# A graph layer and a product-key expert layer: a reordered opening, and layer norm sums moved to ScalarE

**Profiler page.** One profiled execution on the slowest core, in us unless ns is written; L12 is line 12 of the kernel. 1 busy time (PEld: TensorE's weight loads), 2 busy tenths in 40 slices (PEclk: granted clock), 3 DMA queues, 4 the chain that ended last, 5 costly groups with the idle time before them and its releaser, 6 DMA issues.

```text
span 481.2 us, 10708 instructions
## 1 busy us (share of the span) xinstructions
PE 415.9 (86%) x2640; PEld 283.9 (59%) x2640; DVE 450.4 (94%) x3171; ACT 343.6 (71%) x557; POOL 282.0 (59%) x592
## 2 busy tenths in 40 slices
PE   0659999899999999999999999999999999995712
PEld 0449567556765667566756676567656675663201
DVE  5846889999999999999999999999999999999983
ACT  1745666787888779877987788878887798735432
POOL 3831233557656765567656765676557765566462
PEclk9989999999999999999999999999999999999865
DMA  8967613443245423542355325532454241000001
GB/s 275 410 242 253 238 38 129 165 164 116 77 160 177 143 63 146 177 166 75 112 175 176 99 78 176 174 129 65 161 176 150 62 164 33 13 12 3 11 12 33
DMA packets 20332, 62.92 MB, mean 131 GB/s; under 512 B 2299, under 2 KB 16686, under 8 KB 16686
## 3 DMA queue, kind: packets, MB, share of 16 engines
q1 hardware_dynamic: 20270, 62.24, 37.2%
HBM read 55.42 MB, written 3.41 MB: 122 GB/s over the span
## 4 chain that ended last, share of the span: by engine, by line
DVE 40%; POOL 35%; issue 11%; PE 8%; ACT 3%; DMA 1%; POOLq 1%; SPq 0%; DVEq 0%; ACTq 0%
DVE rest L753 8%; DVE s L758 8%; POOL cand L339 7%; DVE s L748 6%; DVE rem L778 5%; POOL prob L367 3%; POOL below L348 3%; POOL mask L422 3%; POOL x2t_lo L409 3%; DVE top L773 3%; POOL sel L376 2%; POOL rstd L401 2%; POOL out_sb L415 2%; PE sim_ps L978 2%; DVE rem L786 2%
## 5 line engine op out<-in xcount | busy, mean ns | idle before, releaser
L937 PE MATMUL agg_ps<-hi,mask 128*128 128x257 f16 x676 | 153.8, 274 | 0.0
L936 PE MATMUL agg_ps<-lo,mask 128*128 128x256 f16 x650 | 146.6, 274 | 5.0 <-DVE lo L674 3.3
L753 DVE MATCH_REPLACE8 rest<-s,sim_sb 128x128 f32<-128x128 f32 x416 | 125.4, 426 | 0.0
L758 DVE MAX8 s<-rest 128x8 f32<-128x128 f32 x416 | 105.5, 432 | 0.0
L748 DVE MAX8 s<-sim_sb 128x8 f32<-128x128 f32 x416 | 104.6, 424 | 0.0
L539 ACT ACTIVATE sim_sb<-sim_ps,wsim_scale 128x512 f32<-128x512 f32 x104 | 70.9, 682 | 38.9 <-PE sim_ps L978 38.9
L753 DVE MATCH_VALUE_LOAD rest<-s,sim_sb 128x8 f32 x416 | 93.2, 229 | 0.0
L978 PE MATMUL sim_ps<-wsim_hi,x2t_hi 128*128 128x512 f16 x208 | 80.2, 386 | 3.3 <-POOL x2t_lo L409 3.3
L978 PE MATMUL sim_ps<-wsim_lo,x2t_hi 128*128 128x512 f16 x208 | 79.9, 384 | 0.0
L978 PE MATMUL sim_ps<-wsim_hi,x2t_lo 128*128 128x512 f16 x208 | 79.8, 384 | 0.0
L937 PEld LDWEIGHTS agg_ps<-hi,mask 128*128 128x128 f16 x676 | 68.1, 101 | 8.6 <-issue 0.5
(11 more groups left out here) (115 smaller groups left out, 811.3 us busy)
## 6 DMA issues: line engine op xcount, KB each, us to landing
raw<-in_adj_t SPq DMA_DIRECT2D x26, 1664.0 KB, 7.0
xs_cur<-xs SPq DMA_DIRECT2D x26, 128.0 KB, 6.9
x_cur<-in_x SPq DMA_DIRECT2D x25, 128.0 KB, 6.7
out_x<-out_sb SPq DMA_DIRECT2D x25, 128.0 KB, 6.2
xs<-in_x SPq DMA_DIRECT2D x3, 768.0 KB, 8.9
x<-in_wq_t SPq DMA_DIRECT2D x1, 2048.0 KB, 14.8
x<-in_keys_t SPq DMA_DIRECT2D x1, 1024.0 KB, 16.7
xs<-in_x SPq DMA_DIRECT2D x1, 896.0 KB, 7.2
```

The source lines that it names most:

```text
L753: done[k] = signal(dve.match_replace(rest[:, k], best[k][:, 0:8], sim_sb[:, b, q], TAKEN), sb_)
L758: last = dve.max(best[k][:, 8:16], rest[:, k])
L936: pe.matmul(agg_ps[b][:, 0:D], mask[:, b, c], lo[:, c], start=False, stop=False)
L937: mm = pe.matmul(agg_ps[b][:, 0:D + 1], mask[:, b, c], hi[:, c, 0:D + 1], start=(c == 0), stop=(c == T - 1))
```

**Timings so far.**

| what | before |
|---|---|
| median of 3 runs (us) | 482.45 (481.09 to 482.51) |
| profiled execution: its time, its span (us) | 482.98, 481.2 |
| VectorE busy | 450.4 us, 94% |
| TensorE busy | 415.9 us, 86% |
| ScalarE, GpSimd busy | 343.6 us, 282.0 us |
| mean granted TensorE clock | 0.967 of full speed |
| masks made by VectorE (L651, L652), three tiles | 4.5 us + 1.7 us busy |
| `bn_stats` of the second layer norm (L830), 26 times | 14.6 us busy |
| `bn_aggr` of the second layer norm (L834), 26 times | 8.5 us busy |

**Computes.**

```python
def layernorm(x): return (x - mean(x)) / sqrt(var(x) + 1e-5)

def gnn(x, adj):                      # x 3327 x 256, adj 3327 x 3327 of 0 and 1
    mask = (adj > 0)
    agg = mask @ x / maximum(sum(mask, 1), 1)
    both = concatenate([x @ W_self + b_self, agg @ W_nb + b_nb])
    return relu(both @ W_comb + b_comb)

def ffn(x):
    q = (x @ W_q)                     # 2 halves, 8 heads, 128
    sim = einsum(q, keys)             # 2 x 8 rows of 128 scores for each x
    sx, sy = top16(sim[0]), top16(sim[1])
    scores, pk = top16(all sums of sx and sy)     # of 256, per head
    h = gelu(x @ down_embed[pk]) * softmax(scores)
    return sum(h * up_embed[pk])      # over 8 heads, 16 experts

x = x + gnn(layernorm(x), adj)
x = x + ffn(layernorm(x))
```

**Patch.** x is loaded and normalised in five groups and not four, and the folded weights are loaded and folded in quarters. The products of tile 0 are put in another order, with folding between them, and tile 0's own part of the combination is made apart from its neighbours' part. Masks of tiles 1, 2 and 3 are made by GpSimd, as is the split of the bias. In each tile the sum for the mean comes from the accumulator of the ReLU on ScalarE, and the sum of squares from an added ScalarE pass over x1; VectorE does neither `bn_stats` nor `bn_aggr` on it. The products with the low part of x2 come last in each group of scores, the transposes of x2 stand behind 18 of 26 chunks of neighbour sums and not 14, and VectorE's wait for earlier results stands later in `take`.

```diff
-    GROUPS = [(T * g // 4, T * (g + 1) // 4) for g in range(4)]
+    GROUPS = [(0, 4), (4, 10), (10, 16), (16, 22), (22, T)]
+    BY_ACT = (0, 1, 3)
+    CH = 13
...
+            def load_first_raw():
+                sp.dma_start(raw[:, 0, 0:CH], adj_t[0][:, 0:CH]).then_inc(raw_first, 16)
+                sp.dma_start(raw[:, 0, CH:T], adj_t[0][:, CH:T]).then_inc(raw_loaded[0], 16)
+            def load_quarter(g):
+                q = slice(4 * g, 4 * g + 4)
+                sp.dma_start(wq_in[:, q], wq_t[:, q]).then_inc(fold_in[g], 16)
+                sp.dma_start(keys_in[:, q], keys_t[:, q]).then_inc(fold_in[g], 16)
...
+            load_x(4)
+            load_first_raw()
+            load_quarter(0)
+            load_quarter(1)
+            load_quarter(2)
+            load_quarter(3)
...
+            def split_bias():
+                pool.wait_ge(cvec_ready, 1)
+                pool.tensor_scalar(cpart[:, 0], cvec[:, 0], 1.0, None, ALU.mult).then_inc(cpart_step, 1)
+                for n in range(2):
+                    pool.wait_ge(cpart_step, 2 * n + 1)
+                    pool.tensor_tensor(cvec[:, n + 1], cvec[:, n], cpart[:, n], ALU.subtract).then_inc(cpart_step, 1)
+                    pool.wait_ge(cpart_step, 2 * n + 2)
+                    pool.tensor_scalar(cpart[:, n + 1], cvec[:, n + 1], 1.0, None, ALU.mult).then_inc(cpart_step, 1)
...
+            def whole_mask(t, b):
+                pool.wait_ge(raw_loaded[b], loads(t, b))
+                if t > 1:
+                    pool.wait_ge(agg_done, t - 1)
+                pool.tensor_scalar(mask[:, b, 0:CA], raw[:, b, 0:CA], 1.0, 0.0, ALU.min, ALU.max).then_inc(mask_act, 1)
+                pool.tensor_scalar(mask[:, b, CA:T], raw[:, b, CA:T], 1.0, 0.0, ALU.min, ALU.max).then_inc(mask_rest, 1)
...
+            def mean_of(t):
+                at_least(pool, rstd_ready, t)
+                pool.wait_ge(r1_ready, t + 1)
+                pool.tensor_scalar(neg_mean[:], r1_sum[:], -1.0 / D, mv[:, t, 0:1], ALU.mult,
+                                   ALU.subtract).then_inc(mean_ready, 1)
             def rstd_of(t):
-                at_least(pool, x2_ready, t)
-                pool.wait_ge(mv_ready, t + 1)
-                pool.tensor_scalar(veps[:], mvb[:, 1:2], EPS, UP ** -2, ALU.add, ALU.mult).then_inc(veps_step, 1)
+                pool.wait_ge(squares_ready, t + 1)
+                pool.tensor_scalar(veps[:], square_sum[:], UP ** -2 / D, EPS * UP ** -2, ALU.mult,
+                                   ALU.add).then_inc(veps_step, 1)
                 pool.wait_ge(veps_step, 2 * t + 1)
                 pool.tensor_tensor(rstd[:], veps[:], neg_half[:, 0:1], ALU.pow).then_inc(veps_step, 1)
                 pool.wait_ge(veps_step, 2 * t + 2)
-                pool.tensor_scalar(shift[:], mvb[:, 0:1], rstd[:], -1.0, ALU.mult, ALU.mult).then_inc(rstd_ready, 1)
+                pool.tensor_tensor(shift[:], neg_mean[:], rstd[:], ALU.mult).then_inc(rstd_ready, 1)
...
+            rstd_of_x(4)
+            split_bias()
+            whole_mask(1, 1)
+            mean_of(0)
             rstd_of(0)
-            low_of_x2t(0)
-            pool.wait_ge(mask_rest, 3)
-            all_tiles(-1, T + 1, step)
+            whole_mask(2, 0)
+            whole_mask(3, 1)
+            residual(1, 1)
+            mean_of(1)
+            rstd_of(1)
+            low_of_x2t(1)
+            all_tiles(0, T + 1, step)
...
-                act.activation(r1[:], ob_ps, ACT.Relu, scale=1.0 / UP).then_inc(r1_ready, 1)
+                at_least(act, mean_ready, t)
+                act.activation(r1[:], ob_ps, ACT.Relu, scale=1.0 / UP, accum_out=r1_sum[:]).then_inc(r1_ready, 1)
+            def squares_of(t):
+                act.wait_ge(mean_ready, t + 1)
+                act.wait_ge(x1_ready, t + 1)
+                act.activation(junk[:], x1[:, t], ACT.Square, bias=neg_mean[:],
+                               accum_out=square_sum[:]).then_inc(squares_ready, 1)
...
+                if live(2):
+                    squares_of(i + 2)
...
             high_of_x(0)
             normalise_x(1)
             high_of_x(1)
-            keep_wab()
-            high_of_x(2)
             normalise_x(3)
             high_of_x(3)
-            mean(0, 0)
+            high_of_x(2)
+            high_of_x(4)
             keep_wsim(0)
             keep_wsim(1)
-            keep_lhs(0)
+            keep_wab()
+            keep_cvec()
+            keep_self()
             keep_wsim(2)
             keep_wsim(3)
+            mean(0, 0)
+            keep_wsim(4)
+            keep_neighbours()
+            keep_wsim(5)
             relu(0)
-            for n in range(4, PH // 2):
-                keep_wsim(n)
+            keep_wsim(6)
+            keep_wsim(7)
+            squares_of(0)
             normalise(0)
-            for g in range(4):
-                high_of_wsim(g)
-                if g == 0:
-                    keep_x2t(0)
-                if g == 3:
-                    mean(1, 1)
-            all_tiles(-1, T + 1, step)
+            keep_x2t(0)
...
-                    if t > 0:
-                        dve.wait_ge(drop_ready, t)
-                        dve.wait_ge(taken_ready, t)
...
-            def stats(t):
-                dve.wait_ge(x1_ready, t + 1)
-                dve.bn_stats(st6b[:], x1[:, t]).then_inc(st_step, 1)
-
-            def mean_and_variance(t):
-                dve.wait_ge(st_step, t + 1)
-                dve.bn_aggr(mvb[:], st6b[:]).then_inc(mv_ready, 1)
...
-                if live(2) and live(0):
-                    take(i, b, b, 0, lambda: stats(i + 2), lambda: mean_and_variance(i + 2))
-                elif live(0):
+                if live(0):
                     take(i, b, b, 0)
-                elif live(2):
-                    stats(i + 2)
-                    mean_and_variance(i + 2)
...
+            for g in range(5):
+                stats_of_x(g)
+            mask_first(0)
+            low_of_x(1)
+            normalise_x(2)
+            normalise_x(4)
+            mask_first(1)
+            low_of_x(3)
+            low_of_x(2)
+            low_of_x(4)
+            largest(0)
+            largest(1)
             count_neighbours(0, 0)
             one_over_count(0, 0)
-            for n in range(4):
-                largest(n)
-            mask_whole(1, 1)
+            largest(2)
+            largest(3)
             largest(4)
-            stats(0)
-            mean_and_variance(0)
-            for n in range(5, PH // 2):
-                largest(n)
+            first_residual()
+            largest(5)
+            largest(6)
+            largest(7)
             scale_wsim()
-            mask_whole(2, 0)
-            for g in range(4):
-                low_of_wsim(g)
-                if g == 1:
-                    count_neighbours(1, 1)
-                    one_over_count(1, 1)
-
-            all_tiles(-1, T, step)
+            first_x2t()
+            low_of_wsim(0, 0)
+            low_of_wsim(0, 1)
+            count_neighbours(1, 1)
+            one_over_count(1, 1)
+            low_of_wsim(1)
+            keep_first_x2t()
+            rank(0, 0, 1, 0)
+            low_of_wsim(2)
+            low_of_wsim(3)
+            rank(0, 0, 1, 1)
+            rank(0, 0, 1, 2)
+            rank(0, 0, 1, 3, None, lambda: count_neighbours(2, 0), lambda: one_over_count(2, 0))
+            all_tiles(0, T, step)
...
+            def first_hi(g):
+                if g == 0:
+                    pe.wait_ge(first_masks[0], 1)
+                pe.wait_ge(hi_ready[g], 1)
+                for c in range(*GROUPS[g]):
+                    if c == max(CH, GROUPS[g][0]):
+                        pe.wait_ge(first_masks[1], 1)
+                    pe.matmul(agg_ps[0][:, 0:D + 1], mask[:, 0, c], hi[:, c, 0:D + 1], start=(c == 0), stop=False)
+            def first_lo(g):
+                pe.wait_ge(lo_ready[g], 1)
+                for c in range(*GROUPS[g]):
+                    if c == max(CH, GROUPS[g][0]):
+                        pe.wait_ge(first_masks[1], 1)
+                    mm = pe.matmul(agg_ps[0][:, 0:D], mask[:, 0, c], lo[:, c], start=False, stop=(c == T - 1))
+                return mm
...
+            def turn_self():
+                pe.wait_ge(wab_kept, 1)
+                for k in range(KD):
+                    mm = pe.transpose(tp_ps[:, KD + k], xs[:, 0, k * P:(k + 1) * P], ident[:])
+                mm.then_inc(self_turned, 1)
+            def combine_self():
+                pe.wait_ge(cvec_ready, 1)
+                pe.matmul(ob_ps, ones_row, cvec[:, 0], start=True, stop=False)
+                pe.wait_ge(wab_kept, 2)
+                pe.wait_ge(self_kept, 1)
+                for q in range(KD, 2 * KD):
+                    pe.matmul(ob_ps, lhs4[:, q], wab[:, q], start=False, stop=False)
+            def turn_neighbours():
+                pe.wait_ge(aggn_ready, 1)
+                for k in range(KD):
```

(152 more changed lines are left out.)

159 lines of the change are left out of this document (99 added, 60 removed).

**Estimate beforehand.** The prediction took VectorE to bound the steady stretch, with TensorE as slow after the change. It took 10 us for the steady tiles and 10 us for the opening off 482.45 us, giving 462.5 us, range 457 to 470 us.

**Outcome.** New time over old: 0.968, so faster.

The kernel after the change takes 466.84 us (median of 4 runs, 466.25 to 467.94) against 482.48 us for the kernel before on the same chip. The ratio is 0.968, with a 95% interval of 0.966 to 0.971. The profiled execution took 466.25 us, and its span is 464.5 us against 481.2 us, 16.7 us shorter. The medians differ by 15.6 us: the profiled execution of the kernel before, 482.98 us, was slower than its median, and that of the kernel after the fastest of its four.

A forecast was written before the change was run, and what follows sets the result against it.

The forecast's parts named there:

- VectorE bounds the steady tiles: Steady stretch: a tile takes 15.70 us, with VectorE busy for all of it and TensorE for 15.10 us.
- the opening: Before the first full step: 10 us gained, from an earlier scale and 3 us less VectorE work behind it.
- The steady part: Steady tiles: layer norm instructions taken off VectorE gain 0.45 us a tile over 23 tiles, 10 us.
- the statistics: Layer norm statistics on VectorE cost 0.49 us a tile, the gap being 0.90 us with them and 0.41 us without.
- the aggregation: Second layer norm instruction on VectorE, estimated at 0.09 us a tile; 0.58 us together with the statistics.
- The pair of lines that the prediction used: Gaps from the start of four maxima to the load behind: 0.90 us with statistics inside, 0.41 us without.
- TensorE as an equal limit: Steady tiles: VectorE would need 15.12 us and TensorE 15.10 us, so waiting for each other loses some of the gain.
- the added pass: ScalarE gains a pass of about 0.6 us in a tile where it is busy for 12.7 us, and can hold it.
- The place of the transposes: Steady tiles: later transposes and low-row products last leave the longer chain to x2 room; no size given.
- The first half of the term: Opening: the scale of the folded weights is ready 6 to 8 us sooner than 50.5 us.
- The second half: Opening: 3 us less VectorE work between the scale of the folded weights and the full steps.
- The way to a slower end: TensorE stands 1 us a tile for x2, the opening gains nothing: 492 us; slower by over 0.3% had chance 0.03.

The follow-up runs named there:

- the steady part alone: Kernel before, old opening kept, with sums on ScalarE, low part of x2 last in the products and transposes behind 18 chunks: 470.50 us, ratio 0.978.

**Why the prediction came out right in its sum, and where its steps missed.**

**The main cause.** VectorE bounds the steady tiles, and the change takes two layer norm instructions off it. Of the 16.7 us by which the span of the profiled execution fell, 9.8 us come from these two in 24 tiles, and 6.9 us from the opening. With mean and variance put back on VectorE, no squares pass on ScalarE and all else as after the change, a tile took 15.71 us and not 15.31 us and the kernel 476.38 us and not 466.84 us. With the steady part alone on the old opening it took 470.50 us, against 481.33 us before on that chip. The forecast was a gain of 20 us, 10 us for each part; the medians show 15.6 us (482.48 to 466.84 us). The steady part came as forecast by luck, since two misses cancel in it, and the opening gave half to two thirds of its 10 us.

**VectorE bounds the steady tiles.** This was right, before and after. The term that missed is the statistics: the prediction had 0.49 us for them, and the steady tiles show 0.32 us. Its estimate for the aggregation, 0.09 us, is what they show. So VectorE was relieved of 0.41 us a tile and not of 0.58 us. The pair of lines that the prediction used lay in the first step of the pipeline, where the statistics did not overlap the maxima ahead of them, and it set one half of `take` against the other instead of the same half with and without. The Trainium skill, "Perfetto Trace Analysis", section "Optimizing Scalar/DVE Operations", says that part of a profiled latency overlaps the next instruction. The trace agrees: in the run with mean and variance back on VectorE the statistics show 0.42 us, and the next instruction starts 0.32 us behind their start.

**TensorE as an equal limit.** The prediction gave TensorE 15.10 us a tile and took 0.13 us off the gain for two engines waiting for each other. This did not happen: the tile fell from 15.70 to 15.31 us, by about what VectorE was relieved of. The 0.17 us too much for VectorE and the 0.13 us taken off for TensorE cancel to 0.45 us where about 0.4 us was measured, and so 10 us were forecast for this part and 9.8 us came. ScalarE could hold the added pass, as forecast: it is busy for 13.40 us of a tile, and was for 12.72 us.

**The place of the transposes.** The prediction said that later transposes and low-row products last leave the longer chain to x2 room. Half of this held. With the transposes 4 chunks earlier TensorE waits for x2, a tile takes 15.48 us, and the kernel 470.47 us: 3.3 us of the 9.8 us are had only with the later place. The sums moved without either order gave 476.46 us, against 482.71 us before on that chip, with a tile of 15.48 us as well. The order of the products gives nothing that can be measured: with the old order the kernel took 466.81 us, though TensorE then waits 0.2 us a tile for the low part.

**The opening.** The prediction had 10 us, and the two profiles show 6.9 us; this is the term that was furthest out. Up to 1.8 us of the 6.9 us are TensorE's clock and not the work that the prediction counted: the clock fell to half for a stretch of the kernel before (0.84 and 0.81 of full speed from 30 to 40 us), and where it did not, on the same opening, the scale of the folded weights was ready at 48.73 us and not at 50.52 us. The new opening without the steady part, set against the kernel before on one chip, was worth 4.95 us (476.38 against 481.33 us). The first half of the term was right: the scale was ready 8.6 us sooner, 6.8 us without those 1.8 us, for a forecast of 6 to 8 us. The last low parts of x are done at 29.28 us and not at 33.15 us, 3.9 us sooner for a forecast of 3 us, and from 20 to 45 us TensorE is busy for all but 0.03 us, at the full clock. The second half failed: 3 us less were forecast between the scale and the first full step, and there are 22.42 us in place of 20.73 us. The prediction had counted VectorE's work alone. Moving the mask of tile 2 to GpSimd took about 2 us out of this stretch, but GpSimd's mask of tile 3 then ran beside the splitting of the folded weights and lengthened one instruction of it from 1.28 to 3.25 us; with that mask moved behind other work the stretch was 20.45 us and the kernel took 464.69 us. VectorE also waits there for TensorE, 1.64 us for the neighbour sums of tile 2 and 1.02 us for the scores of tile 1:

```profile
62.30 0.16 DVE L813 TENSOR_SCALAR deg<-agg_ps 128x1 f32<-128x1 f32 x1 [1.64 <-PE agg_ps L1091]
```

Why they are late was read from the trace alone. TensorE stood 1.13 us for x2 of tile 1, whose squares ScalarE makes at 57.52 us though the mean was there at 54.5 us:

```profile
60.07 0.44 PE L1124 MATMUL tp_ps<-ident,x 128*128 128x128 f32 x2 [1.13 <-ACT x L612]
```

No run tried an earlier place for these squares.

**The way to a slower end** was that squares, root and normalisation would come so late that TensorE stands 1 us a tile. The mechanism exists: it shows in the two runs with the transposes behind 14 chunks, at 0.4 us of waiting a tile. Behind 18 chunks it is gone.

**What to carry to other kernels.**

Price an instruction on a full engine by the distance between the starts of its neighbours, in the same place of a steady period with and without it, and not by its own length or by a row of the first steps. When work moves from a full engine into a chain of three engines, look for the first reader of the result, and move the reader back by what the chain has grown: here it grew by 0.6 us, from 4.5 us to 5.1 us between the start of the ReLU and the start of the normalisation of the same tile, and 4 chunks of 0.22 us made up for it. When work moves from VectorE to GpSimd, look at which VectorE instructions will then run beside it: here one of 1.28 us grew to 3.25 us.

**What was not expected of the hardware.**

- TensorE's granted clock in the opening differs between executions of kernels that do the same there; the scale of the folded weights was ready at 50.52 us in one and at 48.73 us in another. After a wait of 2.92 us it fell to half in the profiled run of the kernel before (0.84 and 0.81 in the windows from 30 to 40 us) and in the run that moves the sums alone (0.84 and 0.82), and stayed at 1.00 behind a wait of the same length in the run of the steady part alone. From 25 to 30 us, ahead of that wait, TensorE had been busy for 2.93 and 2.98 us in the two whose clock fell, and for 3.84 us in the one whose clock stayed. That this decides it is not shown. Of the 14 executions of the kernel before beside the experiments, the four with a mean clock of 0.971 or 0.972 took 480.72 to 481.33 us, and of the ten at 0.964 to 0.968 nine took 482.38 to 482.93 us and one 481.36 us.
- In the page of the kernel before, the maxima of `rank` have a mean of 424 ns, and 276 ns after the change, with starts as far apart in both (the four of one group take 0.77 to 0.78 us). In the six other runs they have 276 to 292 ns. The lengths change within a profile as well: in the kernel before, a load of `take` shows 0.07 us in the step at 77 us and 0.26 us at 234 us. The distances between starts do not follow them.
